# First loads cut in two, three sets of rows, and a new order of all engines in the first attention of a fused transformer kernel

## The diff under test

The rows are normalized and transposed in three sets (tiles 0 and 1, tile 2, tiles 3 and 4) in place of two (0 to 2, 3 and 4). They are loaded in two parts, and each is followed by one half of the projection weights, with a semaphore for each half. The third set is transposed into other PSUM banks. VectorE's transposes of queries and keys wait for their own copies and not for the values' copy; the values' copy is waited for where TensorE weighs them. The loops over tiles in the lists of ScalarE, VectorE and TensorE are written out in another order. GpSimd's low parts from the tenth on wait for the router's distance, and the logits are turned back before the second gate and not after it. The first filler is 23 matmuls and not 29.

```diff
 class AttentionA:
-    SETS = ((0, 3), (3, TILES))
+    SETS = ((0, 2), (2, 3), (3, TILES))
+    LOADS = ((0, 2), (2, TILES))
     PAIRS = HEADS // 2
...
         self.groups = [slice(g * GROUP, (g + 1) * GROUP) for g in range(P // GROUP)]
-        self.x_in = [sem(f"a_x_in{n}") for n in range(len(self.SETS))]
-        self.wa_in, self.ba_in, self.mask_in = sem("a_wa_in"), sem("a_ba_in"), sem("a_mask_in")
+        self.x_in = [sem(f"a_x_in{n}") for n in range(len(self.LOADS))]
+        self.wa_in = [sem(f"a_wa_in{s}") for s in range(2)]
+        self.ba_in, self.mask_in = sem("a_ba_in"), sem("a_mask_in")
         self.ident_in, self.small_in = sem("a_ident_in"), sem("a_small_in")
...
         self.qkv_ready, self.qkv_saved, self.qk_ready = sem("a_qkv_ready"), sem("a_qkv_saved"), sem("a_qk_ready")
+        self.q_saved, self.k_saved = sem("a_q_saved"), sem("a_k_saved")
         self.s_ready, self.max_ready, self.shift_ready, self.p_ready = (
...
         self.low_added, self.meta_moved = sem("a_low_added"), sem("a_meta_moved")
+    def xt_ps(self, n, c):
+        bank = self.att_ps[c] if n == len(self.SETS) - 1 else self.misc_ps[c]
+        return bank[:, 0:(self.SETS[n][1] - self.SETS[n][0]) * P]
     def split_pieces(self, i):
...
     def sp_load(self):
...
         x_view = io["x"].rearrange("(t p) d -> p t d", p=P)
-        for n, (a, b) in enumerate(self.SETS):
+        for n, (a, b) in enumerate(self.LOADS):
             sp.dma_start(self.keep["x"][:, a:b, :], x_view[:, a:b, :]).then_inc(self.x_in[n], 16)
-        sp.dma_start(self.wa[:], io["wa"]).then_inc(self.wa_in, 16)
+            sp.dma_start(self.wa[:, n], io["wa"][:, n]).then_inc(self.wa_in[n], 16)
     def sp_move_meta(self):
...
         act.dma_start(self.keep["ident"][:], io["ident"]).then_inc(self.ident_in, 16)
-        act.dma_start(self.mask_st[:], io["mask_a"]).then_inc(self.mask_in, 16)
+    def act_load_mask(self):
+        self.nc.scalar.dma_start(self.mask_st[:], self.io["mask_a"]).then_inc(self.mask_in, 16)
+    def act_load_small(self):
+        act, io = self.nc.scalar, self.io
         act.dma_start(self.wr_st[:], io["wr"]).then_inc(self.small_in, 16)
...
             act.wait_ge(self.xt_ready, n * DC + c + 1)
-            act.copy(self.xT[:, c, a * P:b * P], self.misc_ps[c][:, 0:(b - a) * P]).then_inc(self.xt_saved, 1)
+            act.copy(self.xT[:, c, a * P:b * P], self.xt_ps(n, c)).then_inc(self.xt_saved, 1)
     def act_router_weights(self):
...
             act.wait_ge(self.k_zero, 1)
-        act.copy(self.q_nat[:], qkv_ps[:, :, 0:HW])
+        act.copy(self.q_nat[:], qkv_ps[:, :, 0:HW]).then_inc(self.q_saved, 1)
         for s in range(2):
...
                 src = qkv_ps[:, s, HW:2 * HW].rearrange("p (c h d) -> p c h d", h=2, d=HD)[:, :, h]
-                act.copy(out[:, :, h * (GROUP + HD):h * (GROUP + HD) + HD], src)
+                ins = act.copy(out[:, :, h * (GROUP + HD):h * (GROUP + HD) + HD], src)
+        ins.then_inc(self.k_saved, 1)
         if i >= RING:
...
     def dve_statistics(self, n):
         dve, (a, b) = self.nc.vector, self.SETS[n]
-        dve.wait_ge(self.x_in[n], 16)
+        dve.wait_ge(self.x_in[min(n, 1)], 16)
         for j in range(a, b):
...
     def dve_transpose_qk(self, i):
         dve = self.nc.vector
-        dve.wait_ge(self.qkv_saved, i + 1)
+        dve.wait_ge(self.q_saved, i + 1)
         if i >= 1:
...
         dve.transpose(self.qT[:], self.q_nat[:].rearrange("p s (c d) -> p (s c) d", d=GROUP))
+        dve.wait_ge(self.k_saved, i + 1)
         dve.transpose(self.kT[:].rearrange("p c h j -> p (c h) j"),
...
         for c in range(DC):
-            if n:
-                pe.wait_ge(self.xt_saved, (n - 1) * DC + c + 1)
+            if n == 1:
+                pe.wait_ge(self.xt_saved, c + 1)
             for j in range(a, b):
-                ins = pe.transpose(self.misc_ps[c][:, (j - a) * P:(j - a + 1) * P], self.xn[:, j, c * P:(c + 1) * P],
+                ins = pe.transpose(self.xt_ps(n, c)[:, (j - a) * P:(j - a + 1) * P], self.xn[:, j, c * P:(c + 1) * P],
                                    self.keep["ident"][:])
...
     def pe_project(self, i, s):
         pe = self.nc.tensor
-        if i == 1 and s == 0:
-            pe.wait_ge(self.xt_saved, len(self.SETS) * DC)
+        if i == 0:
+            pe.wait_ge(self.wa_in[s], 16)
+        if i <= 2 and s == 0:
+            pe.wait_ge(self.xt_saved, (i + 1) * DC)
+        if i == 2 and s == 0:
             pe.wait_ge(self.pad_set, 1)
...
             pe.wait_ge(self.pT_ready, i + 1)
+            pe.wait_ge(self.qkv_saved, i + 1)
             if i >= 2:
...
                 a.pool_add_values(TILES - 1)
+                pool.wait_ge(x1.dist_done, x1.base["dist_done"] + 1)
                 for n in range(9, 15):
...
             def _(act):
...
                 a.act_bias()
+                a.act_load_mask()
                 a.act_save_xT(0)
+                a.act_load_small()
                 a.act_save_xT(1)
                 a.act_save_qkv(0)
+                a.act_save_xT(2)
+                a.act_exps(0)
                 a.act_save_qkv(1)
+                pieces.act_hi(0)
+                pieces.act_hi(1)
+                a.act_exps(1)
+                a.act_save_qkv(2)
+                pieces.act_hi(2)
                 a.act_router_weights()
-                a.act_exps(0)
-                for i in range(TILES - 1):
-                    if i + 2 < TILES:
-                        a.act_save_qkv(i + 2)
-                        for n in a.split_pieces(i):
-                            pieces.act_hi(n)
-                    a.act_exps(i + 1)
+                pieces.act_hi(3)
+                pieces.act_hi(4)
+                a.act_save_qkv(3)
+                a.act_exps(2)
+                pieces.act_hi(5)
+                pieces.act_hi(6)
+                a.act_save_qkv(4)
+                pieces.act_hi(7)
+                pieces.act_hi(8)
+                a.act_exps(3)
+                pieces.act_hi(9)
+                pieces.act_hi(10)
+                pieces.act_hi(11)
+                a.act_exps(4)
                 x1.act_hi(0)
                 x1.act_hi(1)
-                for n in a.split_pieces(TILES - 2):
-                    pieces.act_hi(n)
                 for s in range(S):
...
                     if s == 1:
-                        x1.act_tanh_logits()
                         x1.act_tanh_dist()
                     e1.act_hi(0, s)
+                    if s == 0:
+                        x1.act_tanh_logits()
                     if 3 <= s < 9:
...
             def _(dve):
...
                 a.dve_statistics(0)
+                a.dve_normalize(0)
                 a.dve_bias_lo()
-                a.dve_normalize(0)
                 a.dve_statistics(1)
+                a.dve_statistics(2)
+                a.dve_masks()
                 a.dve_normalize(1)
-                a.dve_masks()
+                a.dve_normalize(2)
                 a.dve_transpose_qk(0)
...
                 a.dve_transpose_qk(1)
+                a.dve_transpose_p(0)
+                a.dve_subtract_max(1)
+                a.dve_transpose_qk(2)
+                a.dve_transpose_p(1)
                 a.dve_router_weights()
-                for i in range(TILES - 2):
-                    a.dve_transpose_p(i)
-                    if i >= 1:
-                        a.dve_normalize_values(i - 1)
-                    a.dve_subtract_max(i + 1)
-                    a.dve_transpose_qk(i + 2)
-                    if i >= 1:
-                        a.dve_add_values(i - 1)
-                    if i == 2:
-                        dve.wait_ge(a.meta_moved, 16)
-                        x1.dve_statistics(0)
-                        dve.wait_ge(a.low_added, i)
-                        dve.wait_ge(a.x_added, i)
-                        x1.dve_statistics(1)
-                a.dve_transpose_p(TILES - 2)
-                a.dve_normalize_values(TILES - 3)
-                a.dve_subtract_max(TILES - 1)
-                a.dve_add_values(TILES - 3)
-                dve.wait_ge(a.low_added, TILES - 2)
-                dve.wait_ge(a.x_added, TILES - 2)
+                a.dve_normalize_values(0)
+                a.dve_subtract_max(2)
+                a.dve_transpose_qk(3)
+                a.dve_add_values(0)
+                a.dve_normalize_values(1)
+                a.dve_transpose_p(2)
+                a.dve_subtract_max(3)
+                a.dve_transpose_qk(4)
+                dve.wait_ge(a.meta_moved, 16)
+                x1.dve_statistics(0)
+                a.dve_add_values(1)
+                a.dve_normalize_values(2)
+                a.dve_transpose_p(3)
+                dve.wait_ge(a.low_added, 2)
+                dve.wait_ge(a.x_added, 2)
+                x1.dve_statistics(1)
+                a.dve_add_values(2)
+                a.dve_subtract_max(4)
+                dve.wait_ge(a.low_added, 3)
+                dve.wait_ge(a.x_added, 3)
                 x1.dve_statistics(2)
```

(66 more changed lines are left out.)

## What the kernel has to compute

```python
x = x + attn_a(layernorm(x))     # 16 heads of 16, groups of 32 tokens, causal inside a group;
                                 # the upper 8 heads are shifted by 16 tokens, and shifted back
x = x + ffn(layernorm(x))        # 8 experts, 256 wide, all computed, weighted per token
x = x + attn_b(layernorm(x))     # window of 64, 16 meta tokens, rotary, 4 key heads
x = x + ffn(layernorm(x))        # the same experts

def router_weights(x):           # inside ffn
    inhibition = sigmoid(x @ Wr / temperature)
    in_zone = (inhibition >= LOWER) & (inhibition <= UPPER)
    distance = abs(inhibition - 1 / e)
    w = exp(-distance / 0.1) * in_zone
    fb = exp(-distance / 0.3) * top2_mask          # where no expert is in the zone
    ...
def expert(x):
    return (silu(x @ Wg) * (x @ Wu)) @ Wd          # experts 0 and 1 have a low-rank part added to each matrix
```

## Where the time went without the edit

| | us |
|---|---|
| median of 3 runs, slowest core | 273.73 (273.43 to 273.92) |
| the profiled execution, slowest core | 273.27 |
| span of the profiled core | 271.4 |
| spans of all cores | 267.7 to 271.4 |
| TensorE matmul busy | 253.4 (93%) |
| VectorE busy | 180.6 (67%) |
| ScalarE busy | 117.1 (43%) |
| GpSimd busy | 82.0 (30%) |

### Its profile

How to read it: one execution, slowest core, us unless ns; L and a number is a source line. 1 busy time by engine, 2 the same in 40 slices (tenths; PEclk the granted TensorE clock), 3 DMA queues, 4 the chain that set the end, 5 groups by cost and what they waited for, 6 DMA issues and landing times. The chain is left out here.

```text
span 271.4 us, 7248 instructions; the slowest of 8 cores (267.7 to 271.4 us)
## 1 busy us (share of the span) xinstructions
PE 253.4 (93%) x2864; PEld 219.8 (81%) x2864; DVE 180.6 (67%) x455; ACT 117.1 (43%) x279; POOL 82.0 (30%) x125
## 2 busy tenths in 40 slices
PE   8799986997999999999999889999999999999993
PEld 3366654796999999998899556767899999999992
DVE  3627566468768657787664888978388657756653
ACT  3245440623344643343347647674633343333330
POOL 0503764060454750011364189836201000000000
PEclk9999999599999999999999999999999999999999
DMA  6992544015000020000003000100000000100001
GB/s 151 279 321 82 149 131 81 5 52 166 0 2 1 2 58 29 2 0 4 1 3 77 0 0 12 50 5 0 2 4 0 0 4 0 34 7 2 0 5 39
DMA packets 8730, 11.93 MB, mean 44 GB/s; under 512 B 1446, under 2 KB 4823, under 8 KB 8696
## 3 DMA queue, kind: packets, MB, share of 16 engines
q1 hardware_dynamic: 7932, 11.24, 14.5%
q10 hardware_dynamic: 764, 0.23, 0.5%
HBM read 10.00 MB, written 0.52 MB: 39 GB/s over the span
## 5 line engine op out<-in xcount | busy, mean ns | idle before, releaser
L837 ACT CAST f_mid_hi<-f_mid 128x256 fp32r<-128x256 f32 (+1 forms) x64 | 27.0, 423 | 63.2 <-DVE f_mid L847 63.2
L847 DVE TENSOR_TENSOR f_mid<-f_up,f_silu 128x256 f32<-128x256 f32 (+1 forms) x64 | 28.4, 444 | 32.6 <-ACT f_silu L829 22.3
L775 PE MATMUL f_out<-w_hi,f_mid_hi 128*128 128x256 f32 x144 | 41.4, 287 | 3.5 <-DVE f_mid_lo L853 3.3
L867 DVE SCALAR_TENSOR_TENSOR x<-f_out,w_fin,x 128x256 f32<-128x256 f32 x72 | 33.9, 481 | 15.3 <-PE f_out L775 12.9
L731 POOL TENSOR_TENSOR w_lo<-stage,w_hi 128x512 fp32r<-128x512 f32 x24 | 32.4, 1369 | 31.8 <-ACT w_hi L726 31.8
L775 PE MATMUL f_out<-w_lo,f_mid_hi 128*128 128x256 f32 x144 | 40.5, 281 | 0.0
L775 PE MATMUL f_out<-w_hi,f_mid_lo 128*128 128x256 f32 x144 | 40.4, 280 | 0.0
L829 ACT ACTIVATE f_silu<-f_gate 128x256 f32<-128x256 f32 (+1 forms) x64 | 25.6, 400 | 29.8 <-PE f_gate L775 29.7
L775 PEld LDWEIGHTS f_out<-w_hi,f_mid_hi 128*128 128x128 f32 x144 | 27.0, 188 | 4.8 <-issue 2.8
L853 DVE TENSOR_TENSOR f_mid_lo<-f_mid,f_mid_hi 128x256 fp32r<-128x256 f32 (+1 forms) x64 | 28.6, 446 | 1.1
L775 PEld LDWEIGHTS f_out<-w_hi,f_mid_lo 128*128 128x128 f32 x144 | 27.2, 189 | 0.0
(11 more groups left out here) (195 smaller groups left out, 599.7 us busy)
## 6 DMA issues: line engine op xcount, KB each, us to landing
stage<-in_pieces SPq DMA_DIRECT2D x24, 256.0 KB, 6.5
aa_wa<-in_wa SPq DMA_DIRECT2D x1, 768.0 KB, 8.7
out<-x SPq DMA_DIRECT2D x4, 128.0 KB, 1.7
x<-in_x SPq DMA_DIRECT2D x1, 384.0 KB, 4.8
lowA<-in_lowA SPq DMA_DIRECT2D x1, 384.0 KB, 10.7
lowB<-in_lowB SPq DMA_DIRECT2D x1, 384.0 KB, 11.9
pb_w<-in_wb SPq DMA_DIRECT2D x1, 384.0 KB, 3.3
at_vw<-pb_v SPq DMA_DIRECT2D x4, 96.0 KB, 2.2
```

Source lines behind the costliest of these rows:

```text
L775: ins = pe.matmul(out_ap, a, b, start=(n == 1), stop=(n == 3 * len(pairs)))
L837: act.copy(f.mid_hi[s % MIDS][:, cols], f.mid[s % 2][:, cols]).then_inc(f.hi_done, 1)
L847: dve.tensor_tensor(f.mid[s % 2][:, cols], f.up_ps[s % 2][:, cols], f.silu[s % 2][:, cols], ALU.mult).then_inc(f.mid_done, 1)
L867: ins = dve.scalar_tensor_tensor(xs, f.out_ps[half][:, k, :], w, xs, ALU.mult, ALU.add)
```

## Expected

The prediction took TensorE (93% busy) to bound the kernel almost everywhere. Start, holes and router at 1.5 us each sum to 4.5 us, from 273.73 to 269.2 us, range 266.9 to 271.9.

## Timing with the edit

Run time stayed within half a per cent, up by 0.34%.

The changed kernel took 274.66 us against 273.86 us for the kernel before, 16 runs each, a ratio of 1.0034 with a 95% interval of 1.0018 to 1.0050: slower by a third of a per cent, where 269.2 us had been forecast. The profiled execution took 275.67 us, its slowest core (core 1) spans 273.8 us, and the eight cores span 269.8 to 273.8 us. The ratios leave out slow runs, those in which the cores of one die show a lower clock or the time lies over 1.5% above the kernel's fastest (1 of 16 here, 2 of 7 in the second experiment, 3 of 12 in the third, 2 of 10 in the fourth), while times in us are medians of all runs. The kernel before ran again beside each group of experiments: 274.85 us beside the first four, 274.59 us beside the last two.

What follows compares the result with a forecast made beforehand.

Steps and rivals of the forecast that it cites:

- the router gives 1.5 us back: Router: with GpSimd held back and logits turned back earlier, slow distance operations and TensorE's 1.94 us wait return 1.5 us.
- held back, the low parts cost nothing: GpSimd's held-back low parts: needed for the fourth expert some ten microseconds later, so holding them costs nothing.
- the start comes 1.5 us earlier and is kept: First projection, at 11.85 us: two tiles, later bias part and half the weights loaded ahead start it 1.5 us earlier.
- the holes shrink by 1 to 2 us: TensorE's holes between 45 and 50 us and around the low clock after: the new order closes 1 to 2 us.
- whatever starts earlier is kept: First fifth of the kernel: whatever makes the first expert matmul (51.46 us) earlier is kept, as the stages behind are full.
- The strongest way to the other side: New wait ahead of TensorE, low clock twice as long (2.5 us), an expert stopped 2 us: 275 us; slower 0.07.

Runs made afterwards that it cites:

- second experiment: The changed kernel with GpSimd's wait for the distance taken out: 272.82 us, ratio 0.9901 to the kernel before.
- the third: The changed kernel with two times three filler matmuls more around the second movement of values: 275.91 us, ratio 1.0015 to the kernel before.
- the fourth: The kernel before with only the front of the change (loads, three sets of rows, order and waits of the start): 274.24 us, ratio 0.9985.
- the first four: Mask's cast moved, GpSimd's wait taken out, six fillers more (each in the changed kernel), front alone (in the kernel before): 274.8, 272.82, 275.91, 274.24 us.
- the last two: The changed kernel with GpSimd's wait moved behind the ranks, 272.37 us; the kernel before with the router's new order alone, 274.16 us.

## Afterwards

### Why the prediction was wrong

The forecast was 269.2 us, in a range of 266.9 to 271.9 us, with a chance of 0.88 for faster; the kernel took 274.66 us against 273.86 us, a ratio of 1.0034 (1.0018 to 1.0050).

**The main cause is GpSimd's new wait.** With that one wait taken out of the changed kernel the time was 272.82 us against 274.85 us for the kernel before beside it (medians of all runs), a ratio of 0.9901 (0.9868 to 0.9933) over the runs compared: the wait costs 1.3%, or 3.6 us, and the rest of the change gains 1.0%. It was meant to keep GpSimd's low parts off the router's two distance operations. It did (0.17 and 0.18 us after, 0.92 and 1.23 us before), and by releasing them exactly when the distance was ready it put them beside the two operations that rank the experts, which went from 0.35 and 0.36 us to 1.03 and 1.34 us. These stand shortly ahead of the low part of the first expert's middle values, for which TensorE waits: 2.37 us in the changed kernel, 0.71 us without the wait. Behind the longer hole the clock fell as well; in the mean of eight cores 1.48 us of full clock were lost between 60 and 70 us, and none without the wait. The two, 1.66 us of wait and 1.48 us of clock, make about 3.1 us of the 3.6 us. With the wait moved on behind the ranks TensorE's hole was again 0.71 us and the ratio 0.9937 (0.9904 to 0.9969), although the low parts came later still, so it is what they run beside and not their lateness that costs.

The traces show which of the router's operations suffer: those with two operands in SBUF (the distance, both rank operations) and the scaling ahead of the distance, while two with one operand in PSUM kept their time beside GpSimd (the zone 0.18 us, the product of the middle 0.51 us). They also show how. GpSimd's low parts take about 1.3 us each, and on all eight cores each of the two rank operations ended 0.21 to 0.22 us after the end of a low part: a tiny operation waited out what was left of a long one, once for each. The Trainium skill, page "SBUF — State Buffer", section "Who interferes with whom", says that a VectorE instruction with two SBUF inputs contends with a GpSimd instruction that reads SBUF; the trace agrees, with 0.35 us for the first rank operation by itself and 1.03 us beside GpSimd.

**The step "the router gives 1.5 us back"** failed by all of its size. From the first expert's first gate product to its first down product it took 10.69 us before and 10.66 us after, in the mean of eight cores. The prediction priced the operations that became free and didn't ask which operations GpSimd would run beside next. Without the wait the same stretch took 8.73 us: 1.96 us were there to be had, more than the 1.5 us, and without the very wait that the prediction counted on for them.

**The step "held back, the low parts cost nothing"** was right in its own argument (no later hole: 0.18 us of TensorE idle between 75 and 110 us, 0.28 us in the kernel before) and wrong in its conclusion, because it looked only at who needs them and not at whom they disturb.

**The step "the start comes 1.5 us earlier and is kept"** was half right. The first projection began 2.1 us earlier (9.34 against 11.43 us). That lead wasn't kept: the second tile's projection began at 14.63 against 14.61 us, and the fifth scores, with the first scores 1.5 us earlier, 0.7 us later than before. On the slowest core VectorE stood 3.16 us for the load of the mask, whose cast stands ahead of two normalizations in its list. The change had itself moved that load back: ScalarE issued it at 4.22 us, against 1.8 us in the kernel before, and it landed at 14.97 us. But with the cast moved behind the normalizations, and the second tile's projection 0.7 us and the first scores 0.8 us earlier, there was 0.55 us of this left at the fifth scores and 0.15 us at the first down product, and the time was 1.0003 (0.9976 to 1.0029) of the kernel before. So "whatever starts earlier is kept" failed on its own: the end of the stretch is not set by where it starts.

**The step "the holes shrink by 1 to 2 us"** failed, because it took for a matter of order what is a wait for instructions. The fifth scores began at 41.88 against 41.20 us, and the first gate 2.0 us later; in all five profiled kernels with the new order it began at 51.1 to 52.0 us, with the old order at 49.9 and 49.7 us. The hole before 46.12 us in the kernel before, the longest in the stretch that the prediction wanted filled, is of this kind too (core 2; "issue" is a wait for nothing that the timeline shows):

```profile
46.12 0.38 PE L654 MATMUL a_att<-aa_v,aa_probsT 32*32 32x17 f32 x25 [1.33 <-issue]
```

Between two such holes lie 127 matmuls with their weight loads, in the old order and in the new one. With six matmuls put in between, the hole moved back by six while the fifth scores stayed at 41.83 us. And each of these holes, 168 of over 0.25 us in the eight kernels that were profiled, ended 1.2 to 1.6 us after a block of 16,384 bytes of instructions had landed. The new order runs the 127 matmuls in 2.8 us (35.47 to 38.28 us on core 0) and then stands 2.28 us; near 40 us the hole was 1.5 to 2.3 us long on the eight cores, against 0.8 to 1.3 us before. The Trainium skill, page "Runtime: NRT & Kernel Launch", section "Instruction fetch mechanics", has instructions come in blocks of 16 KiB, 256 of them, and calls the cost of crossing a boundary mostly hidden; size and spacing agree with the trace, and here the crossing is not hidden.

The further 1.4 us between the fifth scores and the first gate (8.71 us before, 10.07 us after) are the clock's: it took 2.70 us there against 0.80 us, while TensorE's idle time in the stretch fell by 0.7 us. That the longer hole ahead of it brings the low clock fits the kernel with six filler matmuls around that hole, where the clock took 1.21 us in this stretch, but how much of it is the chance of one execution stays open.

**The strongest way to the other side** was priced at 275 us, near what came, by two reasons: a low clock that lasts longer, and an expert stopped for a held-back weight. The first was there in part, the second not at all, and the slowed rank operations are in neither, so that the number came near is luck. And taking the low clock away gains nothing here: six filler matmuls put ahead of the hole at 40 us halved what it took between 40 and 60 us, and the time, 1.0015 (0.9982 to 1.0048), didn't follow, as TensorE then stood longer for its next instructions.

**What gains.** What the change without the wait gains, 1.0% or 2.7 us, shows in the stretch of the router, 2.0 us shorter, and in the full clock behind it (0.53 us), against a first gate that began 1.4 us later. These rows add up to 1.1 us, as much as the two profiled executions differ in the mean of their spans (269.2 and 268.1 us); that of the kernel before was a short one. It needs the orders together: the router's order alone in the kernel before gave 0.9990 (0.9969 to 1.0011), with GpSimd starting 1.57 us ahead of the distance and slowing both of its operations, and the new order of loads and first tiles alone gave 0.9985 (0.9959 to 1.0012). Which of the attention's moves is needed was not tried one by one.

### What to carry to other kernels

A wait that keeps one engine off another's operations moves the collision to whatever follows the release; before adding it, read which operations follow, whether they too have two operands in SBUF, and which of them the bottleneck waits for, and release where there is slack. Price a reordering at the milestone behind the whole stretch and not at its first instruction: here a lead of 2.1 us at the first projection was nothing at the second tile's and a loss of 0.7 us at the fifth scores. Where TensorE runs many 32x32 matmuls in a row, count its instructions between the unexplained holes; if the count is the same in two orders, the holes are waits for instructions. A denser order then only makes them longer, and filler matmuls in them are free but gain nothing by themselves.

### What was not expected of the hardware

- TensorE's supply of instructions sets the pace of the small matmuls. The holes of 0.82 and 2.28 us with no wait behind them lie 127 matmuls apart in the changed kernel, and 127 with the fillers put in, each ended 1.2 to 1.6 us after a block of 16,384 bytes of instructions had landed, and filler matmuls in front of such a hole were free.
- A VectorE operation of 0.35 us with two SBUF operands took 1.03 us when a GpSimd operation of 1.3 us was under way, as it waited for that one's end. Where the two began together (74.84 us on core 1 of the changed kernel), VectorE's low part of the middle kept its 0.50 us and GpSimd's took 1.68 us in place of 1.30 us.
- A small load issued in a busy stretch lands very late: the mask of 16 KB took from 4.22 to 14.97 us while the DMA engines' mean busy share was 1.00 between 10 and 15 us.
- The clock's low stretches and the time are loosely tied: over the runs that the ratios compare, the kernel with six fillers more had a mean granted clock of 0.990, the changed kernel 0.984, and the mean spans of their cores, 271.0 and 271.1 us, are the same. Where TensorE is busy throughout, the clock does cost: core 1 of the changed kernel has 31 matmuls in the five microseconds from 65 us, at a clock of 0.73, and 38 in the five from 70 us, at 1.00.
